# Two layers of graph convolution and experts on one core: routing picks from the logits, bf16 pieces, Wd loaded in the drain, and seven candidate products moved behind the first sweep

**Profile.** How to read it: one execution, slowest core, us unless ns; L and a number is a source line. 1 busy time by engine, 2 the same in 40 slices (tenths; PEclk the granted TensorE clock), 3 DMA queues, 4 the chain that set the end, 5 groups by cost and what they waited for, 6 DMA issues and landing times.

```text
span 1381.2 us, 28276 instructions
## 1 busy us (share of the span) xinstructions
PE 1211.1 (88%) x8404; PEld 1060.6 (77%) x8404; DVE 644.4 (47%) x2591; ACT 359.7 (26%) x979; POOL 849.2 (61%) x884
## 2 busy tenths in 40 slices
PE   4377898898988999978899999999999998479996
PEld 4246677777777777757789999999999997468885
DVE  6334556555555556451245545545545544422221
ACT  8001223222222223350013322322322324212221
POOL 2677777777777775017777777777777750014442
PEclk9557999999999899985679999999999999869998
DMA  7422222222222221133334444444444431575552
GB/s 250 133 54 52 52 55 69 68 59 65 67 58 66 67 61 52 41 113 96 107 104 143 134 145 144 131 145 144 131 145 146 130 114 46 177 253 183 184 183 84
DMA packets 94029, 153.65 MB, mean 111 GB/s; under 512 B 33377, under 2 KB 64556, under 8 KB 93840
## 3 DMA queue, kind: packets, MB, share of 16 engines
q0 software_dynamic: 37504, 102.29, 25.5%
q1 hardware_dynamic: 56464, 50.61, 11.4%
HBM read 123.66 MB, written 28.77 MB: 110 GB/s over the span
## 4 chain that ended last, share of the span: by engine, by line
PE 55%; POOL 22%; issue 11%; DMA 4%; DVE 3%; ACT 1%; SPq 1%; DVEq 0%; POOLq 0%; ACTq 0%
POOL work L519 17%; PE ps L553 10%; PE ps L1762 8%; PE ps L1385 6%; POOL region L519 5%; PE ps L1361 3%; PE ps L1364 3%; PE ps L1328 3%; PE ps L852 3%; DMA work<-g_table,src_now 2%; PE ps L1748 2%; PE ps L926 2%; PE ps L546 2%; PE ps L1306 2%; PE ps L1397 2%
## 5 line engine op out<-in xcount | busy, mean ns | idle before, releaser
L519 POOL DMA_INDIRECT region<-h_table,src_now x392 | 392.2, 1000 | 194.0 <-issue 193.1
L519 POOL DMA_INDIRECT work<-g_table,src_now x392 | 382.9, 977 | 121.5 <-issue 119.7
L553 PE MATMUL ps<-region 128*128 128x48 f32 x1568 | 213.3, 288 | 16.5 <-DMA region<-h_table,src_now 10.5
L553 PEld LDWEIGHTS ps<-region 128*128 128x128 f32 x1568 | 203.9, 207 | 24.0 <-DMA region<-h_table,src_now 14.6
L546 PE MATMUL ps<-work 128*128 128x128 f32 x784 | 149.2, 318 | 82.4 <-DMA work<-g_table,src_now 55.6
L649 DVE TENSOR_TENSOR region<-region,ps 128x128 f32 x392 | 112.8, 288 | 196.2 <-PE ps L546 138.1
L546 PEld LDWEIGHTS ps<-work 128*128 128x128 f32 x784 | 112.6, 207 | 118.2 <-DMA work<-g_table,src_now 70.0
L1721 POOL DMA_INDIRECT hT<-rows,work x32 | 30.8, 962 | 161.2 <-DVE work L1674 94.4
L852 PE MATMUL ps<-work 128*128 128x256 f32 x400 | 117.8, 447 | 2.5 <-ACT work L990 2.5
L1762 PE MATMUL ps<-region,work 128*128 x512 | 116.4, 381 | 0.0
L1762 PEld LDWEIGHTS ps<-region,work 128*128 128x128 f32 x512 | 95.5, 191 | 11.8
(11 more groups left out here) (247 smaller groups left out, 1828.0 us busy)
## 6 DMA issues: line engine op xcount, KB each, us to landing
rows<-work SPq DMA_DIRECT2D x25, 512.0 KB
region<-in_Wd SPq DMA_DIRECT2D x8, 1024.0 KB, 11.8
work<-g_table,src_now POOLq DMA_INDIRECT x392, 2.5
region<-h_table,src_now POOLq DMA_INDIRECT x392, 2.8
work<-in_xT SPq DMA_DIRECT2D x5, 640.0 KB, 9.4
h_table<-work SPq DMA_DIRECT2D x25, 128.0 KB, 1.8
gh_table<-edges SPq DMA_DIRECT2D x25, 128.0 KB, 2.2
region<-gh_table SPq DMA_DIRECT2D x25, 128.0 KB
```

What stands on the lines that cost most here:

```text
L519: g.indirect_dma_start(self.ring[:, j, :], None, self.table, bass.IndirectOffsetOnAxis(ap=self.m.src_now[:, j:j + 1], axis=0)).then_inc(se ...
L553: pe.matmul(m.ps[:, k % 2, c * GWIN:(c + 1) * GWIN], self.ring[:, j, c * P:(c + 1) * P], m.hot1[:, j, :], start=(j % SG == 0), stop=(j % S ...
```

**Starting point.**

| what | value |
|---|---|
| median of the runs | 1378.19 us |
| profiled execution, its own time | 1383.79 us |
| its span | 1381.2 us |
| TensorE busy / GpSimd busy | 88% / 61% of the span |
| granted clock 560 to 580, 600 to 640, 640 to 680 us | 1.00, 0.66, 0.57 |
| granted clock 1200 to 1240, 1240 to 1280 us | 0.57, 1.00 |
| last store of h_table issued (L798) | 612.81 us |
| last normalized block of the first drain transposed into hT (L1013) | 613.56 us |
| last candidate tanh of the second sweep (L1453) | 1172.03 us |
| first load of Wd / load of bd issued | 1194.58 / 1212.9 us |
| the load of bd: holds the queue, lands after its issue | 2.92, 11.4 us |
| logits complete, first operation of the routing (L1606) | 1193.43 us |
| picks complete (L1621) | 1198.62 us |
| counts read (L1624) | 1200.65 us |
| landing of the first fetch of the last stage | 1230.81 us |

**Computes.**

```python
x = x + L0_gnn(layernorm(x), ...)          # relation-wise sums over edges, basis matmuls, relu
x = x + L0_ffn(layernorm(x)[None], ...)[0] # shared MLP plus top 2 of 4 experts
# second graph layer, h = layernorm(x)
msg = h[src] + relvectors[edge_type]
red = segment_sum(msg, dst)
gi = red @ w_ih.T + b_ih
gh = h @ w_hh.T + b_hh                     # its third part is the candidate gate's state part
r = sigmoid(i_r + h_r); z = sigmoid(i_z + h_z)
n = tanh(i_n + r * h_n)
x = x + (1 - z) * n + z * h
# second expert layer, xf = layernorm(x)
H = gelu(xf @ W1 + b1)                     # 256 -> 1024
probs = softmax(H @ Wg + bg)               # 8 experts
assign = argmax(probs)
out = sum over e of where(assign == e, probs[:, e] * (H @ Wd[e] + bd[e]), 0)
x = x + out
```

**Modification.** Four things. The loads of Wd and bd leave the routing and are issued by SyncE in the drain of the second sweep, in turn NIT + 2 behind that turn's row store, once the last tanh is done. The routing picks the expert from the logits; exp, its sum and the reciprocal (the winner's probability) come behind the picks, and a dummy exp stands ahead of it on ScalarE. Node number and probability are split into bf16 pieces (two and three), made by VectorE and GpSimd, so that the placing matmuls are bf16 with 160 columns in place of f32 with 64; row_of is computed first and the fetches start at it. The candidate product of the last seven blocks is left out of the turns; 56 matmuls behind the last turn make them in four PSUM banks, four copies bring them to the space of basis, and one store takes them to gh_table.

```diff
@@ layer0
+    LATE = range(NIT - 7, NB)
+    late_home = [(bank, slice(h * D, (h + 1) * D)) for bank in (AG, L1A, L1B, L2) for h in range(2)][0:len(LATE)]
+    def timely(i):
+        return not (isinstance(i, int) and i >= NIT)
# sync
-            if out and not first(i, 8):
+            if out and not first(i, 8) and not (isinstance(i, int) and i > NIT):
                 sp.wait_ge(gh_out, ghr.reg)
...
-        sp.wait_ge(gh_out, NB)
-        sp.dma_start(io["gh_table"][at(NB - 1), :], m.ghs).then_inc(gh_stored, 16)
+        sp.wait_ge(gh_out, LATE[0] + 4)
+        sp.dma_start(io["gh_table"][LATE[0] * P:NP, :].rearrange("(b p) d -> p b d", p=P), m.basis[:, 0:len(LATE), :]
+                     ).then_inc(gh_stored, 16)
# tensor
-            if out:
-                candidate(i, agg)
+            if out and timely(i):
+                candidate(i)
...
+        pe.wait_ge(x_agg, NB)
+        pe.wait_ge(gh_out, LATE[0])
+        pe.wait_ge(wt_done, NB)
+        pe.wait_ge(a2_done, NB)
+        pe.wait_ge(in_hT, NB)
+        for j, b in enumerate(LATE):
+            bank, cols = late_home[j]
+            for c in range(2):
+                for f in range(2):
+                    mm = pe.matmul(m.ps[:, bank, cols.start + c * P:cols.start + (c + 1) * P], m.whn[:, f, c * P:(c + 1) * P],
+                                   m.hT[:, f, at(b)], start=(f == 0), stop=(f == 1))
+            if j % 2 or b == NB - 1:
+                mm.then_inc(gh_task, 1)
# scalar, behind the turns
+        for j in range(0, len(LATE), 2):
+            n = min(2, len(LATE) - j)
+            act.wait_ge(gh_task, j // 2 + 1)
+            act.activation(m.basis[:, j:j + n, :], m.ps[:, late_home[j][0], 0:n * D].rearrange("p (b d) -> p b d", b=n),
+                           ACT.Copy).then_inc(gh_out, 1)
@@ layer1, sync
-        sp.wait_ge(m.gh_stored, 16 * NB)
+        sp.wait_ge(m.gh_stored, 16 * (NIT - 6))
...
+            if isinstance(i, int) and i == NIT + 2:
+                sp.wait_ge(tanhed, NB)
+                for e in range(NE1):
+                    sp.dma_start(m.Wd[:, e, :, :], io["Wd"][e].rearrange("(c p) d -> p c d", p=P)).then_inc(m.wd_in, 16)
+                sp.dma_start(m.bd, io["bd"].rearrange("(o e) d -> o e d", o=1).broadcast_to([P, NE1, D])
+                             ).then_inc(m.wd_in, 16)
@@ route, sync
-        for e in range(NE1):
-            sp.dma_start(m.Wd[:, e, :, :], io["Wd"][e].rearrange("(c p) d -> p c d", p=P)).then_inc(m.wd_in, 16)
-        sp.dma_start(m.bd, ...).then_inc(m.wd_in, 16)
# vector
         link(v.tensor_reduce(m.col1, m.logit1, AX.X, ALU.max))
-        link(v.tensor_tensor(m.tmp1, m.logit1, per_block(m.col1), ALU.subtract))
-        v.wait_ge(a_step, 1)
-        link(v.tensor_reduce(m.col1, m.prob1, AX.X, ALU.add))
-        link(v.reciprocal(m.col1, m.col1))
-        link(v.tensor_tensor(m.prob1, m.prob1, per_block(m.col1), ALU.mult))
-        link(v.tensor_reduce(m.best, m.prob1, AX.X, ALU.max))
-        link(v.tensor_tensor(m.tmp1, m.prob1, per_block(m.best), ALU.is_lt))
+        link(v.tensor_tensor(m.tmp1, m.logit1, per_block(m.col1), ALU.is_lt))
...
-        link(v.tensor_tensor(last, last, m.padmask, ALU.mult))
+        v.tensor_tensor(last, last, m.padmask, ALU.mult).then_inc(picked, 1)
+        v.tensor_tensor(m.prob1, m.logit1, per_block(m.col1), ALU.subtract).then_inc(picked, 1)
         link(v.tensor_scalar(m.steps, m.iota[:, 0:NB], float(P), None, ALU.mult))
+        v.wait_ge(a_step, 2)
+        link(v.tensor_reduce(m.col1, m.prob1, AX.X, ALU.add))
+        v.reciprocal(m.best, m.col1).then_inc(weighed, 1)
         v.wait_ge(counted, 1)
...
-        link(v.tensor_tensor(m.worth[:, :, 1, :], tiles, per_block(m.tilef, TILES), ALU.is_equal))
-        link(v.tensor_tensor(m.worth[:, :, 0, :], m.worth[:, :, 1, :], per_block(m.name, TILES), ALU.mult))
-        link(v.tensor_tensor(m.worth[:, :, 1, :], m.worth[:, :, 1, :], per_block(m.best, TILES), ALU.mult))
+        link(v.tensor_tensor(m.in_tile, tiles, per_block(m.tilef, TILES), ALU.is_equal))
+        v.tensor_tensor(m.pieces[:, :, 0, :], m.in_tile, per_block(m.name_high, TILES), ALU.mult).then_inc(laned, 1)
+        v.tensor_tensor(m.pieces[:, :, 1, :], m.in_tile, per_block(m.name_low, TILES), ALU.mult).then_inc(laned, 1)
...
+        link(v.tensor_scalar(m.idf, placed_part(0), float(P), None, ALU.mult))
+        link(v.tensor_tensor(m.idf, m.idf, placed_part(1), ALU.add))
+        v.tensor_scalar(m.row_of, m.idf, -1.0, 0.0, ALU.add, ALU.max).then_inc(placed, 1)
...
         v.tensor_copy(m.out_of, m.idf).then_inc(placed, 1)
# scalar
-        act.wait_ge(v_step, 2)
-        act.activation(m.prob1, m.tmp1, ACT.Exp).then_inc(a_step, 1)
+        act.activation(m.warm, m.zeros[:, :], ACT.Exp).then_inc(a_step, 1)
+        act.wait_ge(picked, 2)
+        act.activation(m.prob1, m.prob1, ACT.Exp).then_inc(a_step, 1)
# tensor
         for b in range(NB):
+            if b == 0:
+                pe.wait_ge(p_step, 17)
             if b % CHUNK == 0:
-                pe.wait_ge(laned, b // CHUNK + 1)
-            mm = pe.matmul(m.ps[:, 2, 0:2 * TILES], m.lanehot[:, b, :], m.worth[:, b, :, :]...
+                pe.wait_ge(laned, b // CHUNK + 3)
+            mm = pe.matmul(m.ps[:, PLACED, 0:PIECES * TILES], m.lanehot[:, b, :], m.pieces[:, b, :, :]...
# gpsimd: the three bf16 parts of best (copy, subtract, copy, subtract, copy), then
+        g.wait_ge(weighed, 2)
+        for k in range(3):
+            g.tensor_tensor(m.pieces[:, :, 2 + k, :], m.in_tile, per_block(m.part[:, k, :], TILES), ALU.mult
+                            ).then_inc(p_step, 1)
```

More of the change, by code:

```diff
@@ L62 @@
 ROW = HID + D
+PIECES = 5
 RING = 4
@@ L182, in allocate @@
     m.tT, at = carve(work, at, 2, P)
-    m.lanehot, at = carve(work, at, NB, P)
-    m.worth, at = carve(work, at, NB, 2, TILES)
+    flat, at = carve(work, at, NB * P // 2)
+    m.lanehot = flat.bitcast(BF16).rearrange("p (b c) -> p b c", c=P)
+    flat, at = carve(work, at, NB * TILES // 2)
+    m.in_tile = flat.bitcast(BF16).rearrange("p (b t) -> p b t", t=TILES)
+    flat, at = carve(work, at, NB * PIECES * TILES // 2)
+    m.pieces = flat.bitcast(BF16).rearrange("p (b k t) -> p b k t", k=PIECES, t=TILES)
+    flat, at = carve(work, at, 3 * NB + 1)
+    m.part = flat.bitcast(BF16)[:, 0:3 * NB].rearrange("p (k b) -> p k b", k=3)
+    m.left, at = carve(work, at, 2, NB)
+    m.warm, at = carve(work, at, 1)
     m.HT, at = [carve(work, at + i * HID, MH, P)[0] for i in range(2)], at + 2 * HID
@@ L239, in allocate @@
     m.tilef, at = carve(small, at, NB)
-    m.name, at = carve(small, at, NB)
+    m.name_high, at = carve(small, at, NB)
+    m.name_low, at = carve(small, at, NB)
     m.steps, at = carve(small, at, NB)
@@ L857, in aggregate, with candidate @@
                 mm.then_inc(agg_half, 1)
[L859 to L863, removed]
+        def candidate(i):
             if isinstance(i, int) and i == 7:
@@ L870, in candidate @@
                                    m.hT[:, f, at(i - 7)], start=(f == 0), stop=(f == 1))
-            mm.then_inc(agg_half if agg else gh_task, 1)
+            mm.then_inc(agg_half, 1)
         def turn(i, stages):
@@ L893, in turn @@
                     agfree.up()
-                if out and not first(i, 8):
+                if out and not first(i, 8) and timely(i):
                     pe.wait_ge(gh_out, ghfree.reg)
@@ L942, in turn @@
             if agg:
-                aggregate(1, alone=not out)
-            if out:
-                candidate(i, agg)
+                aggregate(1, alone=not (out and timely(i)))
+            if out and timely(i):
+                candidate(i)
             if mix:
@@ L969, in tensor @@
         turns(pe, turn, 6, tail=1)
+        pe.wait_ge(x_agg, NB)
[11 more added lines that the diff above has]
+                mm.then_inc(gh_task, 1)
     def scalar(act):
-        (wt, covered, sfree, t1, t2, ttfree, l1, a1free, lg, e2, l2, a2free, wtfree, gha, ghl, ghf) = (
+        (wt, covered, sfree, t1, t2, ttfree, l1, a1free, lg, e2, l2, a2free, wtfree, gha, ghf) = (
             Level(act, "f_a" + n, k) for n, k in (
@@ L975, in scalar @@
                 ("l1", 1), ("a1free", 1), ("lg", 2), ("e2", 6), ("l2", 1), ("a2free", 1), ("wtfree", 1),
-                ("gha", 6), ("ghl", 1), ("ghf", 16)))
+                ("gha", 6), ("ghf", 16)))
         s.count_walk(act, covered)
@@ L1038, in turn @@
                                ).then_inc(m.acc_cleared, 1)
[L1039 to L1045, removed]
+            if out and timely(i):
+                act.wait_ge(x_agg, gha.reg)
+                gha.up()
                 if not first(i, 8):
@@ L1580, in sem @@
         return ctx.enter_context(nc.semaphore("rt_" + name))
-    v_step, a_step, p_step, counted, laned = (
-        sem(s) for s in ("v_step", "a_step", "p_step", "counted", "laned"))
+    v_step, a_step, p_step, picked, weighed, counted, laned = (
```

(86 more changed lines are left out.)

**After the run.** Change in run time: +0.68%.

The changed kernel takes 1388.24 us (median of 7 runs, 1385.06 to 1393.53) beside 1379.67 us for the kernel before on the same chip (7 runs, 1377.87 to 1383.41). The ratio is 1.0068 with a 95% interval of 1.0051 to 1.0085: 0.7% slower, where 1376 us had been forecast and the range ended at 1385.

What follows compares the result with a forecast made beforehand. It took TensorE to pace the first drain, GpSimd gathers the following stretch, and stores queued behind SyncE's loads to delay exp and the fetch. Sum: 1378.2 - 5 (drain) + 3 (routing) = 1376 us, range 1366 to 1385.

Steps and rivals of the forecast that it cites:

- The held queue and the late exp: End of second sweep: nine Wd loads hold SyncE's queue about 21 us; block 23's store lands about 1207, exp 1210.
- The loss in the routing: Routing: counts read 10 us later, first fetch 4 to 5 us later, its landing 1 us sooner; 3 us lost.
- the placing, the matmuls that sort the nodes into tiles: Routing: placing matmuls in bf16 pieces need 4 to 6 us instead of 10.94, partly given back waiting for three GpSimd products.
- the 1 us sooner: First fetch after the routing: without Wd loading beside it, it lands 1 us sooner.
- Alone that would be some 9 us: Routing: shorter way to the picks, faster placing and earlier row_of together gain some 9 us, before the early loads' delay.
- The forecast of 1364 us for unhindered stores: Whole kernel: if the row stores are not held up by the Wd loads, it takes about 1364 us.
- The gain of 5 us in the first drain: First sweep's drain: TensorE sets the pace; six blocks without 1.1 us of candidate matmuls give about 6.5 us, counted as 5.
- The start of the second sweep: After h_table's last store: GpSimd gathers begin 6 us earlier; the feared slower case was half-clock candidates holding up sums and indices.

**Why the prediction was wrong.**

The kernel became slower by 8.6 us (1388.24 against 1379.67 us), where the forecast was 1376 us, 2 less than the 1378.2 us known for the kernel before. The main cause of the outcome is that the nine loads of Wd and bd stand in SyncE's queue ahead of the row stores of the last two blocks; the store of the last block but one is issued 11.2 us after its data are ready, and ScalarE, and behind it exp, wait for it. With the loads put back behind the last row store and all else as changed, the kernel takes 1381.3 us, 6.9 less. The same early loads from GpSimd's queue, so that the stores do not stand behind them: 1374.7 us, 13.6 less than the changed kernel and 4 less than the kernel before. The loads moved alone, without the other parts: 1395.2 us, 16 more than before. (Each of these was timed beside the kernel before on its own chip, at 1378.7 or 1378.9 us.) The second cause is the late candidate product: with the candidate matmuls of the last seven blocks moved behind the first sweep and nothing else, the kernel was 2.3 us slower (1381.2 beside 1378.9 us, ratio 1.0001 to 1.0035). With the loads put back, the rest of the routing change adds nothing measurable to that (1381.3). The single costs add up roughly, not exactly; a difference of 2 us between two medians here is at the edge of what the scatter allows.

Step by step:

- **The held queue and the late exp: right.** The prediction had the nine loads hold SyncE's queue from 1175.6 to 1197, the row store of block 23 (the last but one) land at 1207 and exp run at 1210. The trace of the changed kernel has 1174.7 to 1197.1, 1207.3, and 1210. The Trainium skill, page "DMA: Bandwidth & Descriptors", section "Queues, rings and completion order", says that descriptors of one ring are consumed in order, and that a DMA engine takes turns between the queue rows for which it has work. The traces agree: behind the loads in one queue the row store landed at 1207.3, after the last of them (1205.6); with the loads on GpSimd's queue it landed at 1188.9, though all the loads had been issued ahead of it and the last landed only at 1200.0. From issue to landing it needed much the same, 9.7 and 9.2 us; what was lost is the 11.2 us for which the load issues kept it from being issued.
- **The loss in the routing: under-sized.** It was put at 3 us. From the last logits to the end of the kernel the trace has 4.5 us more, and the medians with and without the early loads differ by 6.9. The first fetch of the last stage was put 4 to 5 us later than before and came 6.1 us later (5.4 of them since the last logits). The delay up to the reading of the counts was right (9.5 us later behind the last logits, 10 forecast). The term that was sized wrong is the placing, the matmuls that sort the nodes into tiles: from the counts to the fetch 4.1 us were gained (18.7 us in place of 22.8), where the forecast's 10 us later counts and 4 to 5 us later fetch take 5 to 6. The bf16 matmuls take 3.7 us in place of 10.9, but they start 6.8 us after the tile flags (2.95 before), since they wait for three products on GpSimd of 2.2 us each (6.57 us). Nor did the fetch land the 1 us sooner that had been counted with no weights loading beside it: the first took 4.7 us to land (4.5 before), the second 5.6 (6.1 before). The Trainium skill, page "SBUF — State Buffer", section "SBUF: two separate sides", says that a VectorE operation with two SBUF inputs and a GpSimd operation that reads SBUF keep each other out for a whole instruction. The trace agrees for VectorE: its first product, begun 0.1 us ahead of GpSimd's first, took 0.99 us, and the second, of the same shape and begun while GpSimd's was running, took 2.32. No hold of GpSimd shows (its products took 2.10 to 2.27 us).
- **"Alone that would be some 9 us": the fetch yes, the time no.** With the loads behind the last row store the first fetch indeed comes 22.4 us after the last logits, not 30.2. But TensorE then waits 14.95 us for bd, the last of the loads of the experts' weights, which lands at 1229.8 us, and from the last logits to the end nothing is gained (178.8 against 178.5 us). In the kernel before, bd is issued at 1212.9 us and lands 11.4 us later, at 1224.3; the prediction did not take this as the next limit. The forecast of 1364 us for unhindered stores falls with it, and with the 5 us counted for the first drain: the kernel whose stores are unhindered and whose weights are early (the loads from GpSimd's queue) takes 1374.7 us.
- **The gain of 5 us in the first drain (the turns behind the last step of the first sweep): wrong in sign.** This step failed: in place of the gain, the kernel with this change alone lost 2.3 us. The last store of h_table comes only some 2.4 us earlier, and the gathers that need it then wait 5.3 us longer (the next point). The forecast took TensorE to set the pace of all turns and counted the 1.1 us of the eight candidate matmuls in each of six. Of the five distances between the expert output matmuls of two turns, the first two became 0.8 to 0.9 us shorter (14.4 to 13.5 or 13.6), the last three only 0.2 each (beside a trace of the old order at full clock), 2.3 us in all. In those last turns TensorE waits 1.1 us for ScalarE in either kernel, and where the candidate matmuls stood it now waits 0.68 us for VectorE (L1162). From one turn's expert output matmuls to the next turn's it is 9.94 and 9.77 us, as these two timelines show (the kernel before, then the changed one).

```profile
583.20 5.47 PE L926 MATMUL ps<-work 128*128 128x128 f32 x24
...
590.82 1.03 PE L952 MATMUL ps<-work 128*128 128x256 f32 x4
...
595.85 2.92 PE L926 MATMUL ps<-work 128*128 128x128 f32 x24
...
600.76 1.03 PE L952 MATMUL ps<-work 128*128 128x256 f32 x4
```

```profile
584.80 1.03 PE L964 MATMUL ps<-work 128*128 128x256 f32 x4
...
594.07 0.67 PE L962 MATMUL ps<-work 128*128 128x256 f32 x2 [0.68 <-DVE work L1162]
594.57 1.03 PE L964 MATMUL ps<-work 128*128 128x256 f32 x4
```

The first timeline also shows what one trace can hide: the same 24 matmuls take 5.47 us at a granted clock of 0.50 (the lower of its two levels, 1.2 of 2.4 GHz) and 2.92 us one turn later at 1.00. That stretch made one turn of the kernel before 3.2 us longer (13.3 against 10.0 in another trace of the same code), so the 5.3 us by which the last store of h_table is earlier in the changed kernel's trace (607.5 against 612.8) are not the gain of the change.

- **The start of the second sweep: the wait that was left out.** The prediction let GpSimd's gathers begin 6 us earlier with the earlier store and feared only for TensorE's own work. In fact the gathers waited for a semaphore that TensorE raises in program order behind the 56 late matmuls: 9.2 us from the last store of h_table to the first gather, 3.4 before. With that one increment set ahead of the matmuls it is 3.4 again and the kernel takes 4.8 us less (1376.5 against 1381.3 us, both with the loads put back). Whether TensorE's late matmuls then still cost something is not settled: from the first gather to the last logits that one trace has 579.2 us, some 2 more than the two with the old order (577.0 and 577.4).

What stays open: the medians say 8.6 us, and the traces explain 4.5 in the last part and about 3 around the start of the second sweep (5.3 to 5.8 us longer wait, 2.4 us shorter drain); whether the rest is scatter or something else was not tried. Nor do the traces reach the medians elsewhere: 12.1 of the 16 us for the loads moved alone, and 10.3 of the 13.6 us between the changed kernel and the one with its loads on GpSimd's queue, lie behind the last logits. The early loads on GpSimd's queue and the early credits were not run together.

**What to carry to other kernels.**

A bulk load moved to an idle time is not free because its bytes are: ask what stands behind it in the queue that issues it, and who waits for that. Here the small store was needed by ScalarE to free one buffer, and the exp behind it was in the way of all; the same loads from another queue turned a loss of 0.7% into a gain of 0.3%. Work moved "into the shadow" of an engine's program also delays every semaphore increment that stands behind it, and a chain that becomes shorter only uncovers the next limit, which has to be looked up (here the landing of the last weight) before the gain is counted.

**What the runs showed of the hardware.**

- Eight loads of 1 MB held SyncE's issue queue for 18.6 us; on GpSimd's queue all nine were issued in 8.8 us. The transfers were done no sooner for it: from the first issue to the last landing the nine took 30.9 us on SyncE's queue and 35.4 us on GpSimd's, with the core's whole DMA traffic at 349 GB/s (1176 to 1204 us) and 378 GB/s (1172 to 1198 us), row stores included.
- A store of 640 KB in two transfers, issued from another queue while those loads were being transferred, landed in 9.2 us; in the same queue, behind their end, it needed 9.7 us to land, but only after a wait of 11.2 us to be issued.
- A GpSimd product of 128x800 elements in bf16 took 2.1 to 2.3 us; the same on VectorE took 0.99 us when begun 0.1 us ahead of GpSimd's and 2.32 us when begun while GpSimd's was running.
- Of TensorE's clock: 24 matmuls of 128x128 in f32 took 5.47 us at a granted clock of 0.50 and 2.92 us at 1.00, in one trace and 13 us apart.
- Scatter: two kernels whose code is the same up to there (the one before, and the one with only the loads moved) issued the first gather of the second sweep at 616.2 and 607.7 us, so times of day from a single pair of traces cannot carry a claim of 5 us.
